# Transposed x in one contiguous piece a partition, loaded inside the even steps

**Profile.** The page is one execution under the profiler, slowest core; times in us unless marked ns, Lnnn a source line. Parts: engine busy times, 40 slices in busy tenths (PEclk is TensorE's granted clock), DMA queues, the critical chain, the costliest instruction groups (busy, mean ns, idle before and its releaser), DMA issues.

```text
span 1969.2 us, 40446 instructions; the slowest of 8 cores (1948.4 to 1969.2 us)
## 1 busy us (share of the span) xinstructions
PE 1876.2 (95%) x14882; PEld 1026.5 (52%) x14882; DVE 1210.5 (61%) x1836; ACT 946.9 (48%) x1261; POOL 383.2 (19%) x476
## 2 busy tenths in 40 slices
PE   4898999999999788999999999999999999999997
PEld 4666777777776533444444444444444444444443
DVE  0364656787878667975655655656556556556553
ACT  1475677677676533333444444435344434444340
POOL 2011112243221173311211211111111112112110
PEclk9999999999999899999999999999999999999998
DMA  9979898788877625166266374473562653653645
GB/s 144 231 199 275 248 283 251 231 255 258 226 208 178 181 64 134 48 166 131 89 161 136 100 166 109 127 161 102 145 150 87 169 132 85 161 134 106 152 93 167
DMA packets 260193, 317.38 MB, mean 161 GB/s; under 512 B 176928, under 2 KB 201632, under 8 KB 255904
## 3 DMA queue, kind: packets, MB, share of 16 engines
q1 hardware_dynamic: 210720, 193.14, 37.8%
q0 software_dynamic: 49280, 121.65, 24.7%
HBM read 251.82 MB, written 37.75 MB: 147 GB/s over the span
## 4 chain that ended last, share of the span: by engine, by line
PE 88%; DMA 6%; DVE 2%; issue 2%; ACT 1%; POOL 1%; SPq 0%; DVEq 0%; POOLq 0%; ACTq 0%
PE pb L827 24%; PE pb L919 15%; PE pb L643 11%; PE pS L827 7%; PE pb L656 5%; PE pb L757 4%; PE pb L767 3%; PE pD L919 3%; PE pS L919 3%; PE pD L827 2%; DMA wk_sb<-wk 2%; PE pb L690 2%; PE pb L886 1%; DMA xTb<-xT 1%; PE pb L733 1%
## 5 line engine op out<-in xcount | busy, mean ns | idle before, releaser
L919 PE MATMUL pb<-ring,hqT 128*128 128x512 fp8e4 x1408 | 390.9, 379 | 0.0
L577 POOL TENSOR_TENSOR ht<-ht,hq 128x512 f32<-128x512 f32 x112 | 141.7, 1265 | 476.9 <-ACT hq L1480 476.9
L827 PE MATMUL pb<-wgs,xA 128*128 128x512 fp8e4 x896 | 229.9, 379 | 0.0
L919 PEld LDWEIGHTS pb<-ring,hqT 128*128 128x128 f16 x1408 | 137.8, 98 | 166.7 <-issue 3.1
L1501 ACT ACTIVATE ht<-ht,cons,qm 128x1024 f32<-128x1024 f32 x128 | 148.7, 1231 | 95.8 <-DVE qm L1198 89.3
L1143 DVE TENSOR_TENSOR ht<-pb,ht 128x512 f32<-128x512 f32 x128 | 88.4, 691 | 148.5 <-ACT ht L1461 98.1
L827 PE MATMUL pb<-wus,xS 128*128 128x512 fp8e4 x672 | 172.4, 379 | 0.0
L1461 ACT ACTIVATE ht<-pb,cons,xsc 128x512 f32<-128x512 f32 x128 | 99.7, 779 | 145.3 <-PE pb L827 103.0
L643 PE MATMUL pb<-xTb,wq_sb 128*128 128x128 bf16 x2048 | 127.6, 226 | 37.7 <-DMA wq_sb<-wq 23.7
L1206 DVE TENSOR_SCALAR hq<-ht 128x1024 f16<-128x1024 f32 x128 | 87.3, 693 | 120.9 <-DMA hqT<-hq 88.3
L1178 DVE TENSOR_REDUCE amp<-ht 128x1 f32<-128x1024 f32 x128 | 154.9, 1210 | 2.1 <-issue 0.2
(11 more groups left out here) (180 smaller groups left out, 3091.8 us busy)
## 6 DMA issues: line engine op xcount, KB each, us to landing
ring<-w_hbm SPq DMA_DIRECT2D x128, 512.0 KB, 4.6
x_c<-x SPq DMA_DIRECT2D x32, 512.0 KB, 8.5
s_hbm<-x_c SPq DMA_DIRECT2D x32, 512.0 KB, 6.2
s1x<-s_hbm SPq DMA_DIRECT2D x32, 512.0 KB, 3.7
r2t<-s_hbm SPq DMA_DIRECT2D x32, 512.0 KB, 5.6
y<-r2t SPq DMA_DIRECT2D x32, 512.0 KB, 2.7
wgs<-wg POOLq DMA_DIRECT2D x12, 1024.0 KB, 27.0
p0in<-wu POOLq DMA_DIRECT2D x24, 512.0 KB, 7.4
```

Of the source, the lines that this page charges most:

```text
L577: eng.tensor_tensor(hsl, hsl, gsc[p % 2], ALU.mult).then_inc(p_m1, 1)
L827: mm = eng.matmul(bank[:], xo[:, x0 + ic * 128:x0 + (ic + 1) * 128], wsb[:, w0 + ic * step:w0 + ic * step + 512], start=first and ic == 0, ...
L919: mm = eng.matmul(bk[r][:], hqT[k][:, kt * 128:(kt + 1) * 128], ring[l % 4][:, wo_:wo_ + 512], start=(kt == 0), stop=(kt == 31))
```

**Timings so far.**

- time, median of 3 runs: 1968.74 us (1967.72 to 1969.67)
- the profiled execution: time / span of its slowest core (5): 1970.73 / 1969.2 us
- spans of cores 0 to 7: 1954.5, 1957.7, 1950.1, 1959.2, 1961.2, 1969.2, 1948.4, 1961.1 us
- longest single wait of TensorE for `xTb`, from 60 to 345 us, cores 0 to 7: 2.0, 8.1, 2.5, 4.8, 6.0, 8.5, 0.8, 6.6 us
- core 5, TensorE busy: whole span: 1876.2 us (95%)
- core 5, TensorE busy from 140 to 160 us; granted clock there: 11.51 of 20 us; 0.74
- core 5, TensorE busy from 160 to 340 us and from 360 to 620 us: 178.93 of 180; 259.83 of 260 us
- core 5, busy share of the DMA engines from 100 to 140, 140 to 160, 160 to 340 us: 0.67, 1.02, 0.90
- load of a pair of transposed x, issue to landing, least / median / most of 16: 7.3 / 12.1 / 32.7 us

**Reference program.**

```python
# x: 4096 tokens x 1024 for each core
q, k, v = x @ W_q, x @ W_k, x @ W_v            # 16 heads of 64
# per head and token, sequentially:
k_C = k_t @ C_QV;  G += outer(k_t, k_C)
S_K += outer(k_t, k_t);  C_QV += outer(q_t, v_t)
o_t = q_t @ (S_K @ C_QV - G)
x = layernorm(x + o @ W_o)
# feed-forward with ternary weights and activations rounded to 8 bits
w_q = clip(round(w / mean(|w|)), -1, 1) * mean(|w|)
y = bitlinear(silu(bitlinear(x, w_gate)) * bitlinear(x, w_up), w_down)
out = layernorm(x + y)
```

**Change tried.** The host lays transposed x out by pairs of chunks: row `cp * 128 + p` holds what partition `p` needs of pair `cp`, 8 blocks of 256 float32, one after the other. A load then reads one run of 8 KB a partition where it read 8 runs of 1 KB; what lands in the buffer is the same. The load of pair `i / 2 + 2` moves from ahead of the odd step `i + 1` into the even step `i`, ahead of the third of the step's weight items; step 0 has no items, and its load stands at the end of the step.

```diff
+def xT_before(i):
+
+    units = sums_at(i) if i < 14 else quants_at(i)
+    return units[2] if i % 2 == 0 and 0 < i < NC - 4 else None
...
-    xT_d = nc.dram_tensor("xT", [D, T], F32, kind="ExternalInput").ap()
+    xT_d = nc.dram_tensor("xT", [NP * 128, 2 * D], F32, kind="ExternalInput").ap()
...
                 e.wait_ge(t_V, 4 * (cp - 1))
-                eng.dma_start(out=xTb[cp % 2].ap().rearrange("p (ic t) -> p ic t", ic=8),
-                              in_=xT_d[:, cp * 2 * C:(cp + 1) * 2 * C].rearrange(
-                                  "(ic p) t -> p ic t", p=128)).then_inc(d_xT[cp % 2], 16)
+                eng.dma_start(out=xTb[cp % 2][:], in_=xT_d[cp * 128:(cp + 1) * 128, :]
+                              ).then_inc(d_xT[cp % 2], 16)
...
             def pump(i):
                 for k in sums_at(i):
+                    if k == xT_before(i):
+                        xT_load(i // 2 + 2)
                     sum_load(k + NPS - 1)
...
                 for u in quants_at(i):
+                    if u == xT_before(i):
+                        xT_load(i // 2 + 2)
                     if u > 0:
                         unit_out(u - 1)
+                if i == 0:
+                    xT_load(2)
...
             for i in range(-2, NC + 1):
-                if i % 2 == 1 and (i + 3) // 2 < 16 and i > 0:
-                    xT_load((i + 3) // 2)
```

More of the change, by code:

```diff
@@ L1623 @@
     for b in range(NCORE):
-        in_maps.append(dict(x=x[b], xT=np.ascontiguousarray(x[b].T), wq=wq, wk=wk, wv=wv, wo=wo,
+        xT = np.ascontiguousarray(x[b].T.reshape(8, 128, NP, 2 * C).transpose(2, 1, 0, 3))
+        in_maps.append(dict(x=x[b], xT=xT.reshape(NP * 128, 2 * D), wq=wq, wk=wk, wv=wv, wo=wo,
                             wg=wg, wu=wu, wd=wd, trium=trium, ident=ident))
```

**Estimate beforehand.** TensorE was taken to bound the kernel, busy 95% of the span. Removing 10.2 us at pair 3 and 3 us at the start gains core 5 13 us; the slowest core then gives 1955.5 us, between 1948 and 1964.

**Effect.** The edit saved 0.86% of the run time.

| | before | after |
|---|---|---|
| time, median of 5 runs | 1968.74 us | 1956.05 us |
| ratio after / before, 95% interval | | 0.9914 [0.9894, 0.9934] |
| profiled execution: time / span of the slowest core | 1970.73 / 1969.2 us | 1952.95 / 1951.4 us |
| pair 0, issue to landing, range over the cores | 10.8 to 15.5 us | 7.0 to 8.3 us |
| end of step 0 (last matmul of `W_o` of chunk 0), mean and range over the cores | 87.7 (82.8 to 91.7) us | 77.5 (75.3 to 79.1) us |

It stands for about 17 us. The attention stage of the kernel before ends at 701 to 713 us on the cores, later than the 690 us given ahead.

The account below looks back on a forecast made before the run.

Parts of the forecast that it names:

- Three us are won at the start, 1.5 on each of two loads: Kernel start: the two loads of transposed x ahead of wk each save an estimated 1.5 us, 3 us in all.
- Long pieces make the load quicker: Loads of transposed x: long pieces save an estimated 1.5 us on each of the two loads ahead of wk.
- The wait for the load of pair 3, before step 4, costs 10.2 us on core 5 and vanishes: Core 5: TensorE's 8.5 us stall plus 1.7 us of slower matmuls should vanish through earlier issue and fewer small pieces.
- Six buffers should absorb the held weight reads: Even steps: last weight items wait until V of their pair is done, 4 us in step 6, which buffers should absorb.
- The limit moves to another core, which gains less: Slowest core: core 5 gains 13 us, core 7 about 10, core 0 little; the limit moves to about 1955.5 us.
- the strongest way to the other side: Late weight reads delay VectorE and ScalarE sums, hence TensorE, 2 us in 13 even steps: about 1984 us; chance of slower 0.06.

**Why the time was foretold and its reasons were not.**

The main cause of the gain is the start. The kernel waits there on a queue of loads, and the first two loads of transposed x (pairs 0 and 1, 1 MB each, ahead of the weights `wq` and `wk` in the queue) were slow because the rows of the old matrix lay 16 KB apart. With them quicker, step 0, the first chunk of the attention stage, ends at 77.5 us in place of 87.7 (mean over the cores). The prediction said 1955.5 us, 13.2 less than before, and the median of 1956.05 lies close to it; the ratio of undisturbed executions, 0.9914, stands for about 17 us less. The sum came near by two errors that largely cancel: the start was taken too small and the load of pair 3, as a matter of its place in the queue, too large. That is luck, not a mechanism foreseen. Below, each step of the prediction stands in italics, in short.

*Three us are won at the start, 1.5 on each of two loads.* This term was mis-sized, and the 1.5 us was worked out from no row. It measured 10.2 us. Pair 0 landed 10.8 to 15.5 us after its issue before and 7.0 to 8.3 after, so that load alone came 2.5 to 7.8 us sooner, core by core, not 1.5; pair 1, behind it and `wq`, landed after 25.6 to 33.0 us before and 21.1 to 22.3 after. With the new layout for these two loads alone the kernel took 1953.2 us in both of its undisturbed executions, as little as with the whole change. The trace of the kernel before had a sign of it: pair 0, first in its queue, took 10.8 us to land on one core and 15.5 on another that runs the same program; bytes alone do not explain that.

*Long pieces make the load quicker.* The mechanism was another. With 8 pieces of 1 KB a partition as before, and the rows only padded from 16 to 17 KB, pair 0 landed after 7.7 to 9.6 us and the kernel took 0.9927 [0.9903, 0.9951] of the time before. The packets were as many as before (49280 in that queue). Storing each pair as one compact megabyte, still in 1 KB pieces, gave 0.9931. One run of 8 KB a partition, with the loads in their old places, gave 0.9904 [0.9878, 0.9930]: the piece length may be worth a few us more (step 0 ends at 75.7 us against 78.5), but the intervals overlap.

By the Trainium skill, "DMA: Bandwidth & Descriptors", section "Latency and other measured facts", DMA copies were slow with a row pitch at a large power of two (2 MiB and more), 4 KiB of padding restored the rate, and the advice is to pad by a few KiB or to lay tiles out contiguously. The padded and the compact matrix agree with that cure. But the copies of that page of the Trainium skill still ran at 207 GB/s with a pitch of 512 KiB, against 214 at the full rate, while here a pitch of 16 KB was already slow (pair 0 after 10.8 to 15.5 us), and 1 KB of padding sufficed (7.7 to 9.6 us); for this kernel the measurement decides. By the Trainium skill, same page, section "Why small descriptors are slow (HBM only)", each packet and each descriptor carries a fixed overhead. These runs show the effect of the pieces as the lesser part at 1 KB a piece: pair 0 after 7.7 to 9.6 us with 1 KB pieces on 17 KB rows, after 6.8 to 8.1 us with 8 KB pieces and the loads in their old places.

*The wait for the load of pair 3, before step 4, costs 10.2 us on core 5 and vanishes.* It vanished, on every core, and on core 5 step 4 did become 10.1 us shorter (29.5 to 19.4). But with the new order alone the wait was gone too, step 4 lasted 24.2 us in the mean where it had lasted 25.3, and the kernel took 0.9993 [0.9975, 1.0012] of the time before: taking this wait away by order alone won nothing that shows. What the prediction read as the cost of one late load was the backlog of a queue: three megabyte reads and pair 3, issued within 3 us, and somebody has to be last. With pair 3 moved ahead, a weight read was last. VectorE then stood up to 12.7 us before a sum (up to 5.6 before), and TensorE up to 6.1 us for the PSUM bank that VectorE empties behind it. With the whole change the same route is still there, smaller: VectorE waits up to 10.0 us and TensorE up to 3.3.

*Six buffers should absorb the held weight reads.* They did not in step 4; this is the route that the prediction itself named as the strongest way to the other side. It priced it at 2 us in each of 13 steps; the long wait that it made came once, in step 4, and took back about what the order had won there. In the whole change the layout shortens the backlog as well, and step 4 lasts 21.0 us where it lasted 25.3; but with the layout alone it lasts 21.1 us too.

*The limit moves to another core, which gains less.* Half right. The limit did move, from core 5 at 1969.2 us to cores 0 and 4 at 1951.4 in the profiled executions, and core 0 gained only 3.1 us there. But the slowest core is another one from execution to execution: after the change it was cores 0 and 4, core 2 and core 3 in the three undisturbed ones. So a forecast from one core's wait in one profile is weak. In all undisturbed runs the mean span of a core fell by 13 us (1958 to 1945), of which the start is 10, and the time of the slowest by about 17 (ratio 0.9914): the slowest core was 9 us above the mean before and 6 after. Why the cores came closer together is not shown. The start is a candidate, as step 0 ended between 82.8 and 91.7 us before and between 75.3 and 79.1 after; but core 5, the slowest of the profiled execution before, ended it at 87.0, below the mean of the cores. With the new layout undone for the first two loads alone, the kernel still took 0.9967 [0.9948, 0.9986]: 3 to 10 us stem from the later loads. The two parts, 16 and 6.5 us, add up to more than the whole; the interval of the second allows for that, and the first rests on two executions.

What stays open: why rows 16 KB apart read slowly, and whether other pitches than 16 KB do, as only 16 KB, 17 KB and the compact megabyte were run; why the 4 us that step 4 gained with the layout alone are not seen at the end of the attention stage (618.3 us from the end of step 0, against 618.4 before), and whether the feed-forward stage's 3.9 us more in the profiled execution are more than chance. The layout alone shows 1251.5 us there, as before (1251.6), and the cores of one profiled execution differ by 5 to 11 us in that stage.

**What to carry to other kernels.**

Where loads wait in one queue, a late load is no evidence against its place in the queue: moving it ahead makes another one late, so look for what waits for the loads that it passes, and make the loads cheaper first. Before packing data for longer pieces, look at the distance in memory between the rows that a load reads together; here 1 KB of padding on 16 KB rows brought most of what the new layout did. Here every load ahead of the first weights was on the path at the start of the kernel, so a saving there counted on all cores: step 0 ended 4.9 to 14.8 us earlier, core by core.

**What the runs showed of the hardware that was not expected.**

- A load of 1 MB in 1024 pieces of 1 KB, first in its queue, landed 10.8 to 15.5 us after issue with rows 16 KB apart and 7.7 to 9.6 us with rows 17 KB apart; with all pieces in one compact megabyte, 8.9 to 10.9; with 128 pieces of 8 KB 6.6 to 8.3 us over the kernels that had them.
- With rows 16 KB apart the landing differed by 4.7 us between cores that ran the same program; after the change by 1.3 us.
- After an idle time of 6.1 us that VectorE caused, 64 matmuls took 5.98 us in place of 3.75 (granted clock 0.83 over the 20 us around them); after 8.5 us that a load caused they took 5.46 (0.74). TensorE lost time behind either wait.
